# Output stage of a graph layer: first product scaled by ScalarE, gathered part added by an accumulating DMA

**Trace summary.** One profiled execution on the slowest core, in us unless ns is written; L12 is line 12 of the kernel. 1 busy time (PEld: TensorE's weight loads), 2 busy tenths in 40 slices (PEclk: granted clock), 3 DMA queues, 4 the chain that ended last, 5 costly groups with the idle time before them and its releaser, 6 DMA issues.

```text
span 1901.4 us, 26402 instructions
## 1 busy us (share of the span) xinstructions
PE 1634.6 (86%) x7707; PEld 1249.7 (66%) x7707; DVE 1583.7 (83%) x4322; ACT 953.6 (50%) x1789; POOL 996.4 (52%) x1008
## 2 busy tenths in 40 slices
PE   5888974999999998788898879999799899888996
PEld 4566652777777776556565657767577777776774
DVE  7999974888888888777887868988688888898986
ACT  2222213555555555555565546666355555555554
POOL 0000005767777767577787847877444444444540
PEclk8999985999999999799999989999899899898998
DMA  6444477888888887677777757777566566565662
GB/s 217 156 161 177 176 271 263 278 278 295 285 287 291 282 299 252 201 243 243 241 236 256 243 172 260 253 260 257 169 198 200 191 204 204 187 226 191 216 205 87
DMA packets 179592, 433.09 MB, mean 228 GB/s; under 512 B 24558, under 2 KB 26218, under 8 KB 179432
## 3 DMA queue, kind: packets, MB, share of 16 engines
q0 software_dynamic: 71120, 233.10, 38.4%
q1 hardware_dynamic: 87180, 159.65, 23.8%
q10 hardware_dynamic: 21132, 38.50, 5.4%
HBM read 354.13 MB, written 77.03 MB: 227 GB/s over the span
## 4 chain that ended last, share of the span: by engine, by line
PE 41%; DVE 38%; issue 7%; ACT 5%; DMA 3%; POOL 3%; another core or an unknown queue 2%; SPq 1%; DVEq 1%; ACTq 0%; POOLq 0%
PE bank L1113 8%; PE bank L1114 8%; PE bank L1115 8%; PE bank L1197 7%; DVE stage L796 7%; PE bank L1199 7%; DVE split L841 4%; DVE rows L841 3%; DVE one_hot L837 3%; DVE stage L792 3%; ACT split L527 2%; POOL split L448 2%; DVE stage L1055 2%; DVE stage L1058 2%
## 5 line engine op out<-in xcount | busy, mean ns | idle before, releaser
L448 POOL DMA_INDIRECT split<-scaled_g,index_slots x490 | 530.1, 1082 | 361.2 <-PE bank L1199 258.7
L448 POOL DMA_INDIRECT rows<-scaled_g,index_slots x392 | 426.6, 1088 | 203.2 <-PE bank L1199 113.1
L1197 PE MATMUL bank<-split,one_hot 128*128 128x512 f32 x882 | 377.4, 428 | 133.5 <-DVE rows L841 55.6
L527 ACT CAST split<-split 128x512 fp32r<-128x512 f32 x490 | 300.1, 617 | 362.5 <-PE bank L1199 187.8
L841 DVE TENSOR_TENSOR split<-split 128x512 fp32r<-128x512 f32 x490 | 337.0, 688 | 69.6 <-ACT split L527 35.9
L527 ACT CAST split<-rows 128x512 fp32r<-128x512 f32 x392 | 240.0, 617 | 265.6 <-PE bank L1199 179.1
L1197 PEld LDWEIGHTS bank<-split,one_hot 128*128 128x128 f32 x882 | 170.3, 193 | 247.8 <-issue 102.8
L837 DVE TENSOR_SCALAR one_hot<-node_id,dst_slots 128x128 fp32r<-128x128 f32 x882 | 253.2, 287 | 93.9 <-PE bank L1199 51.2
L1113 PE MATMUL bank<-weights,operands 128*128 128x512 f32 x784 | 323.8, 413 | 4.2 <-DMA operands<-turned_x 4.2
L1114 PE MATMUL bank<-weights,operands 128*128 128x512 f32 x784 | 315.7, 403 | 0.0
L1115 PE MATMUL bank<-weights,operands 128*128 128x512 f32 x784 | 315.6, 403 | 0.0
(11 more groups left out here) (201 smaller groups left out, 2508.6 us busy)
## 6 DMA issues: line engine op xcount, KB each, us to landing
turned_x<-operands SPq DMA_DIRECT2D x49, 512.0 KB, 3.0
operands<-turned_x SPq DMA_DIRECT2D x49, 512.0 KB
stage<-values SPq DMA_DIRECT2D x98, 256.0 KB
stage<-in_x SPq DMA_DIRECT2D x96, 256.0 KB, 2.5
scaled_g<-nodes SPq DMA_DIRECT2D x49, 256.0 KB, 3.4
own_rows<-scaled_g SPq DMA_DIRECT2D x49, 256.0 KB
values<-stage ACTq DMA_DIRECT2D x49, 256.0 KB
combine<-values SPq DMA_DIRECT2D x49, 256.0 KB
```

The source lines that it names most:

```text
L448: pool.indirect_dma_start(out=plain(row_ring[k % RING]), out_offset=None, in_=table, in_offset=bass.IndirectOffsetOnAxis(ap=index_slots[:, ...
L527: act.copy(hi_ring[k % SPLIT], plain(row_ring[k % RING])).then_inc(s["chunk_rounded"], 1)
L1197: pe.matmul(gcn_banks[seq % 2][:, :], one_hot[:, slot, :], hi_ring[slot], start=k == 0, stop=False, skip_group_check=True)
```

**Old kernel.**

- median of 3 runs: 1901.71 us (1901.36 to 1905.87)
- profiled execution: 1903.18 us, its span 1901.4 us
- TensorE, VectorE busy: 1634.6 us (86%), 1583.7 us (83%)
- ScalarE, GpSimd busy: 953.6 us (50%), 996.4 us (52%)
- mean granted TensorE clock: 0.941 of full speed
- DMA: 433.09 MB, mean 228 GB/s
- chain that ended last: PE 41%, DVE 38%, issue 7%, ACT 5%, DMA 3%

**Reference program.**

```python
Q = relu(x @ Wq + bq);  V = x @ Wv + bv
Q = relu(layer_norm(Q));  H = pi / (2 m) * sum(Q, axis=1) ** 2
cosQ, sinQ = Q * cos(H), Q * sin(H)
out  = cosQ @ (cosQ.T @ V) + sinQ @ (sinQ.T @ V)
norm = cosQ @ sum(cosQ, 0) + sinQ @ sum(sinQ, 0) + 1e-10
gcn  = segment_sum((x @ Wg)[src] * coef, dst) + bg
y = relu(layer_norm(out / norm + gcn + V, gamma, beta))
result = layernorm(x + y)
```

**Change tried.** ScalarE scales the cosine product into `stage` (step 4). GpSimd then issues a DMA that adds the gathered part from DRAM onto `stage`; it stands in GpSimd's order behind the gather that waited for chunk 5 of the tile. VectorE adds the scaled sine product with the row sum (step 7, before 6) and no longer multiplies the sums by -1/D; ScalarE does that ahead of its squares. The later steps move on by one. TensorE signals the cosine product by itself. SyncE no longer loads the gathered part.

```diff
             def out_loads(i, j, r):
                 n = i * OUT_STEPS + j
-
-                sp.wait_ge(o_stored[j], i * 16)
-                sp.wait_ge(s["combined_stored"], n * 16 + 16)
-                sp.dma_start(stage[:, 2 + j, :], dram_rows(combined, n, P)).then_inc(oc_loaded[j], 16)
...
+            def add_combined(step):
+                i, at_step = step // PER_TILE, step % PER_TILE
+                for n, j, at in in_flight(at_step, i, OUT_STEPS, 4) if step >= 0 else ():
+                    if at == 5:
+                        pool.wait_ge(s["o_added1"], done(n))
+                        pool.wait_ge(s["combined_stored"], n * 16 + 16)
+                        pool.dma_start(stage[:, 2 + j, :], dram_rows(combined, n, P), accum_op=ALU.add)\
+                            .then_inc(oc_added[j], 16)
...
                     ).then_inc(landed[k % RING], 16)
+                    if seq >= OUT_SEQ:
+                        add_combined((seq - OUT_SEQ) * PER_TILE + k - RING)
...
+            for step in range(OUT_LOOPS * PER_TILE - RING, (OUT_LOOPS + 1) * PER_TILE):
+                add_combined(step)
...
+            def o_scale(n, i, j):
+                act.wait_ge(s["o_cosine"], done(n))
+                act.wait_ge(s["o_norm_ready"], done(n))
+                act.wait_ge(o_stored[j], i * 16)
+                act.activation(stage[:, 2 + j, :], banks[3 + 2 * (j % 2)][:, :], ACT.Copy,
+                               scale=stats[:, 4 + j % 2, 4:5]).then_inc(s["o_added1"], 1)
...
                 act.wait_ge(s[f"o_stats{which}"], done(n))
+                act.activation(st[:, 1:2], st[:, 0:1], ACT.Copy, scale=-1.0 / D).then_inc(s[f"o_mean{which}"], 1)
+                act.wait_ge(s[f"o_mean{which}"], done(n))
...
-                        if at == 8:
+                        if at == 4:
+                            o_scale(n, i if at <= k else i - 1, j)
+                        if at == 9:
                             o_root(n, j, 1)
-                        if at == 11:
+                        if at == 12:
                             o_root(n, j, 2)
-                        if at == 14:
+                        if at == 15:
                             o_last(n, j, TAIL if after_last(n + 1) else P)
...
-            def less_mean(link, j, total):
-
-                link(total)
-                return dve.tensor_scalar(stats[:, j, 1:2], stats[:, j, 0:1], -1.0 / D, None, ALU.mult)
-
             def o_mix(i, n, j):
                 z, slot = stage[:, 2 + j, :], j % 2
-                link = linked("mix_linked", n, 2)
                 dve.wait_ge(s["o_products"], done(n))
-                dve.wait_ge(s["o_norm_ready"], done(n))
-                dve.wait_ge(oc_loaded[j], i * 16 + 16)
-                link(dve.scalar_tensor_tensor(z, banks[3 + 2 * slot][:, :], stats[:, 4 + slot, 4:5], z,
-                                              ALU.mult, ALU.add))
-                total = dve.scalar_tensor_tensor(z, banks[4 + 2 * slot][:, :], stats[:, 4 + slot, 5:6], z,
-                                                 ALU.mult, ALU.add, accum_out=stats[:, j, 0:1])
-                less_mean(link, j, total).then_inc(s["o_stats1"], 1)
+                dve.wait_ge(oc_added[j], i * 16 + 16)
+                dve.scalar_tensor_tensor(z, banks[4 + 2 * slot][:, :], stats[:, 4 + slot, 5:6], z,
+                                         ALU.mult, ALU.add, accum_out=stats[:, j, 0:1]).then_inc(s["o_stats1"], 1)
...
-                        if at == 6:
+                        if at == 7:
                             o_mix(i if at <= k else i - 1, n, j)
-                        if at == 9:
+                        if at == 10:
                             o_affine(i if at <= k else i - 1, n, j)
-                        if at == 12:
+                        if at == 13:
                             o_factors(n, j)
...
-                            pe.wait_ge(s["o_stats1"], freed(n, 2))
+                            pe.wait_ge(s["o_added1"], freed(n, 2))
                             o_norms(n, slot)
                             o_product(0, slot, [0, 1])
                         if at == 1:
-                            o_product(0, slot, [2, 3])
+                            o_product(0, slot, [2, 3]).then_inc(s["o_cosine"], 1)
                         if at == 2:
+                            pe.wait_ge(s["o_stats1"], freed(n, 2))
                             o_product(1, slot, [0, 1])
```

More of the change, by code:

```diff
@@ L187, in build_layer @@
             "q_kept", "angle_ready", "cos_sin_ready", "m_summed", "m_hi", "moment_ready",
-            "moment_hi", "sums_kept", "sums_turned", "cs_rounded", "o_products", "o_hi", "o_norm_ready", "o_stats1", "o_squared1", "o_squared2",
+            "moment_hi", "sums_kept", "sums_turned", "cs_rounded", "o_products", "o_cosine", "o_added1", "o_mean1", "o_mean2", "o_hi", "o_norm_ready", "o_stats1", "o_squared1", "o_squared2",
             "o_final", "o_scaled2", "dve_chain", "edges_f", "ident_ready", "raw_split",
@@ L194, in build_layer @@
             "factor_spread", "cs_split", "o_split", "o_normed", "o_root1", "o_stats2",
-            "o_root2", "variance_linked", "factors_linked", "norm_linked", "mix_linked",
+            "o_root2", "variance_linked", "factors_linked", "norm_linked",
             "affine_linked", "o_factors_linked", "g_raw_loaded", "q_raw_loaded", "v_raw_loaded",
@@ L205, in build_layer @@
         ox_loaded = [sem(f"ox_loaded{n}") for n in range(2)]
-        oc_loaded = [sem(f"oc_loaded{n}") for n in range(4)]
+        oc_added = [sem(f"oc_added{n}") for n in range(4)]
         o_stored = [sem(f"o_stored{n}") for n in range(4)]
@@ L474, in _ @@
             for name in ("g_x_hi", "g_kept", "chunk_rounded", "q_rect", "q_root",
-                         "q_kept", "m_hi", "o_hi", "o_root1", "o_root2", "o_scaled2"):
+                         "q_kept", "m_hi", "o_hi", "o_root1", "o_root2", "o_scaled2", "o_added1", "o_mean1", "o_mean2"):
                 act.sem_inc(s[name], LEAD)
@@ L1031, in o_norm @@
                 dve.tensor_scalar(st[:, 4:6], pair, st[:, 7:8], None, ALU.mult).then_inc(s["o_norm_ready"], 1)
-            def less_mean(link, j, total):
-                link(total)
-                return dve.tensor_scalar(stats[:, j, 1:2], stats[:, j, 0:1], -1.0 / D, None, ALU.mult)
             def o_mix(i, n, j):
                 z, slot = stage[:, 2 + j, :], j % 2
-                link = linked("mix_linked", n, 2)
                 dve.wait_ge(s["o_products"], done(n))
-                dve.wait_ge(s["o_norm_ready"], done(n))
-                dve.wait_ge(oc_loaded[j], i * 16 + 16)
-                link(dve.scalar_tensor_tensor(z, banks[3 + 2 * slot][:, :], stats[:, 4 + slot, 4:5], z,
-                                              ALU.mult, ALU.add))
-                total = dve.scalar_tensor_tensor(z, banks[4 + 2 * slot][:, :], stats[:, 4 + slot, 5:6], z,
-                                                 ALU.mult, ALU.add, accum_out=stats[:, j, 0:1])
-                less_mean(link, j, total).then_inc(s["o_stats1"], 1)
+                dve.wait_ge(oc_added[j], i * 16 + 16)
+                dve.scalar_tensor_tensor(z, banks[4 + 2 * slot][:, :], stats[:, 4 + slot, 5:6], z,
+                                         ALU.mult, ALU.add, accum_out=stats[:, j, 0:1]).then_inc(s["o_stats1"], 1)
             def o_affine(i, n, j):
                 z, st = stage[:, 2 + j, :], stats[:, j, :]
-                link = linked("affine_linked", n, 4)
+                link = linked("affine_linked", n, 3)
                 dve.wait_ge(s["o_root1"], done(n))
@@ L1057, in o_affine @@
                 dve.wait_ge(ox_loaded[j % 2], i * 32 + (j // 2 * 16 + 16))
-                total = dve.scalar_tensor_tensor(z, z, 0.0, stage[:, j % 2, :], ALU.max, ALU.add,
-                                                 accum_out=st[:, 0:1])
-                less_mean(link, j, total).then_inc(s["o_stats2"], 1)
+                dve.scalar_tensor_tensor(z, z, 0.0, stage[:, j % 2, :], ALU.max, ALU.add,
+                                         accum_out=st[:, 0:1]).then_inc(s["o_stats2"], 1)
             def o_factors(n, j):
@@ L1103, in _ @@
             for name in ("g_x_turned", "g_summed", "bins_used", "chunk_summed", "gcn_summed",
-                         "v_summed", "q_summed", "m_summed", "o_turned", "o_normed", "o_products"):
+                         "v_summed", "q_summed", "m_summed", "o_turned", "o_normed", "o_cosine", "o_products"):
                 pe.sem_inc(s[name], LEAD)
```

**Estimate beforehand.** In the output stage no engine was free (VectorE about 88%, TensorE about 90%). Net stalls of 1.5 to 3 us times 48 plus some lower clock gave 70 to 150 us, less the loop ends: 1980 us, range 1895 to 2050.

**Outcome.** Run time went up by 11.6%.

The changed kernel took 2125.71 us, median of 10 runs, against 1903.79 us of the kernel before beside it: ratio 1.116, 95% interval 1.113 to 1.120. The forecast was 1980 us, range 1895 to 2050.

What follows compares the result with a forecast made beforehand.

Steps and rivals of the forecast that it cites:

- The late transfer: Output stage, each tile: the gathered part, issued by GpSimd after chunk 5, lands 4.5 to 6.6 us from chunk 5.
- The work behind the wait: VectorE, step 7: mix 0.75 us and split 0.69 us follow the transfer before TensorE's step 8, 6 to 8 us altogether.
- The net idle of TensorE: Output stage: stalls of 2.3 to 4.3 us per tile, 1.5 to 3 us net of idle replaced, times 48.
- The clock: Output stage: some lower TensorE clock after stalls, matmuls at 0.43 us instead of 0.23; no size of its own.
- What VectorE's saving is worth: Output stage: about 1.05 us less VectorE work per tile cuts TensorE's idle, at most some 35 us, nearer 15 to 20.
- The way in which it would not be slower: Output stage: transfer lands within about 3 us of chunk 5 or TensorE lags; waits vanish, about 1888 us; chance faster 0.18.

**Why the direction and the mechanism were right and the size was not.**

**The main cause.** VectorE waits for the accumulating transfer, and this wait stands in its order ahead of the split and the norm without which TensorE cannot start the next tile. With the same transfer issued onto a spare tile and nobody waiting for it (the gathered part is then missing from the output) the kernel took 1866.9 us; with the wait, 2125.7 us. All else of the change gains about 35 us against the kernel before, so the wait costs about 259 us.

**The late transfer: right.** The prediction put 4.5 to 6.6 us between TensorE's chunk 5 and the landing: a gather of 1.0 us in front on GpSimd, its own issue of 1.0, and 2.5 to 4.6 of transfer. In the changed kernel the gather took 0.95 us and the transfer landed 4.4 us (median) after the start of its issue, which held GpSimd 1.0 us; 5.4 us in all. The 2.5 us was the median of 96 loads over the whole execution of the kernel before, not of its output stage, and 2.5 and 4.6 us both already ran from issue to landing, so the issue was counted twice; the sum held all the same. In kernels with fewer stalls the transfer's median was 5.0 to 6.4 us from the issue. The Trainium skill, "DMA: Bandwidth & Descriptors", section "Anatomy of one DMA — SWDGE (gpsimd) path", fits 2.0 us plus bytes over 436 GB/s for one DMA; for 256 KB that is an estimate of 2.6 us. The accumulating transfers measured here, in a queue behind the gathers, took 1.8 us longer than that at the median of the changed kernel.

**The work behind the wait: right, one piece short.** The prediction counted the mix (0.75 us) and the split (0.69 us) before TensorE can go on. The norm (VectorE's factors of the row for the tile in between) stands there too: TensorE's transposes for the following tile wait for it. In the trace they start 2.05 us after the mix does, not 1.44. This adds 0.6 us to a stall.

**The net idle of TensorE: right as a total, in part by luck.** 1.5 to 3 us for each of 48 tiles was forecast, 72 to 144 us, and the page shows 119.6 us more idle after VectorE's saving is taken off. But the stalls were fewer and each was longer. The prediction excepted one tile of four and then multiplied by all 48; the trace has 35 stalls over 3 us in the output stage, 4.5 us on average, where the kernel before has 3. Net of what they replace that is 3.4 us each.

**The clock: this step failed.** The prediction saw that matmuls ran at 0.43 us instead of 0.23 after one 4.4 us wait in the trace before, but its sum of 70 to 150 us left next to nothing for it beyond the idle. That trace held the price. For 9 us after this wait TensorE was busy and made 28 matmuls; in the next 8 us it made 43. Windows of the kernel before:

```profile
1623.00:1632.00 9.00, 8.86 (x28) 7.51 (x29) 6.01 (x18) 2.21 (x5) 0.94 (x1) 0.50 0.25 94
1632.00:1640.00 8.00, 8.00 (x43) 6.75 (x42) 7.61 (x22) 3.59 (x7) 3.28 (x5) 1.00 0.70 223
```

At a clock of 0.50 such a stretch of 9 us holds about 4.5 us of work, so as an estimate the stall costs another 4.5 us, as much as the wait itself. In the changed kernel three tiles of four have a stall of 3.7 to 6.3 us, and the granted clock of the stage fell from 0.94 to 0.79 (1380 us to the last tiles). The same 7707 matmuls cost TensorE 100.1 us more. Added to the idle of 119.6 it gives the 219.7 us of the span. The forecast of 1980 us was 78 us above the kernel before, near the low end of its own sum. With the clock's 100 us it would have been about 2080 us; the 0.6 us of the norm, at 35 stalls, brings about 21 more, and the rest is idle time beyond those 78 us.

**What VectorE's saving is worth: undersized.** It was put at 15 to 20 us, 35 at most. With the transfer left out the kernel took 1869.4 us beside 1901.9, so 32 us, the later steps included: TensorE idled 19.1 us less, and its busy time fell by 12.6 us, as the clock rose from 0.95 to 0.97 in the stretch 1500 to 1800 us. The clock's term was missing on this side too.

**The way in which it would not be slower was a real one.** The prediction named it: the transfer comes in time, and the kernel takes about 1888 us. With the transfer issued one chunk earlier and the mix and all later steps one step later, with the complete output, the kernel took 1889.3 us (ratio 0.992, 0.989 to 0.995). Either shift alone was not enough: 2062.4 us with the earlier issue, 1944.5 us with the later mix. And with only the order within one step turned round, so that the mix came behind the split and the norm, 1995.6 us.

**What to carry to other kernels.**

A load that is made dependent (here, because it adds onto a result) stops being free: count from the event that releases it, through the queue it stands in and its landing, to the first instruction of the busiest engine that comes behind its waiter in program order, and compare that with the work this engine has in hand. In an in-order engine put the instruction that waits behind those that feed others, and shift it by whole steps until the room is larger than the latency. Where TensorE is the busy engine, price a recurring stall nearly twice, once as idle and once as the matmuls at half rate after it (here 119.6 and 100.1 us), and take the second price from a stall that the trace already holds. It is not enough to look at idle time: two kernels here with the same idle time of TensorE, 247.5 us, took 1889 and 1867 us.

**What the runs showed of the hardware.**

- Idle and clock: 35 stalls of 3.7 to 6.3 us were each followed by matmuls at 0.43 us instead of 0.23, until 4.4 to 13.5 us after the stall's end. In the four kernels that were slower than before, the stretch from 1360 us on had 29.1 to 126.1 us more idle and 20.5 to 93.6 us more busy time of TensorE, so 0.67 to 0.81 us busy for each 1 us idle.
- The clock also fell behind short waits: with the transfer issued one chunk earlier and the mix one step later, TensorE was never idle for over 1.4 us at a time in the output stage. Behind two waits of 0.7 and 1.4 us, close together, the mean granted clock over 7 us was 0.55.
- An accumulating DMA of 256 KB from GpSimd held it 1.02 us and landed 4.4 us (median, changed kernel) to 6.4 us (mix one step later) after the issue began. It was slower than 4.4 us in every kernel with fewer stalls, but it does not simply follow the load: at DMA shares of 0.48, 0.56, 0.63, 0.68 and 0.75 the medians were 4.4, 5.6, 5.0, 6.4 and 5.4 us. The reason was not looked for.
- With nobody waiting for it, the transfer raised the DMA share from 0.64 to 0.79 and GpSimd's busy time by 21% (1500 to 1800 us), and the time did not change (1869.4 us without it, 1866.9 with it): neither is near the path here.
